# Attention's sums fetched ahead of the next head's loads, two-part head loads laid row first, and no maxima beyond the last round

## The diff under test

SyncE fetches the sums of a round in a step of its own, `fetch_sums`: for the second round of a head it stands ahead of the next head's loads, for the first round after `shift_rows`. VectorE inverts them after maximum number 27 in place of 47. The two-part loads (32 rows: 16 dimensions in 2 parts) take the dimension as outer and the part as inner index, so that rows of the two parts alternate; the single-part loads of `q_high` fill every second row to match. In the round before the last, the 20 maxima that belong to a round past the end are neither computed nor reduced.

```diff
-INVERSE_AT = 47
+INVERSE_AT = 27
...
-                    def head_rows(which, first, n, h, tokens):
-                        return parts[which, first:first + n, ds(h * HD, HD), tokens]
+                    def head_rows(which, part, h, tokens):
+                        return parts[which, part, ds(h * HD, HD), tokens]
+
+                    def both_rows(which, h, tokens):
+                        return parts[which, 0:2, ds(h * HD, HD), tokens].rearrange("s d c -> d s c")
...
-                            sp.dma_start(q[0:32, :], head_rows(0, 0, 2, h, mine)).then_inc(sem("high_loaded"), 16)
-                            sp.dma_start(q[32:48, :], head_rows(0, 1, 1, h, mine)).then_inc(sem("high_loaded"), 16)
-                            sp.dma_start(q[48:64, :], head_rows(0, 0, 1, h, mine)).then_inc(sem("high_loaded"), 16)
-                            sp.dma_start(k[0:32, :], head_rows(1, 0, 2, h, everything)).then_inc(sem("high_loaded"), 16)
-                            sp.dma_start(k[32:64, :], head_rows(1, 0, 2, h, everything)).then_inc(sem("high_loaded"), 16)
+                            sp.dma_start(q[0:32, :], both_rows(0, h, mine)).then_inc(sem("high_loaded"), 16)
+                            sp.dma_start(q[32:64:2, :], head_rows(0, 1, h, mine)).then_inc(sem("high_loaded"), 16)
+                            sp.dma_start(q[33:64:2, :], head_rows(0, 0, h, mine)).then_inc(sem("high_loaded"), 16)
+                            sp.dma_start(k[0:32, :], both_rows(1, h, everything)).then_inc(sem("high_loaded"), 16)
+                            sp.dma_start(k[32:64, :], both_rows(1, h, everything)).then_inc(sem("high_loaded"), 16)
...
+                    def fetch_sums(it):
+                        sp.wait_ge(sem("o_saved"), it + 2)
+                        sp.dma_start(sm[:, :], osb[HD:P:32, :]).then_inc(sem("sums_loaded"), 16)
+
                     def finish(it):
                         h, half, n = it // 2, it % 2, it + 1
-                        sp.wait_ge(sem("o_saved"), n + 1)
-                        sp.dma_start(sm[:, :], osb[HD:P:32, :]).then_inc(sem("sums_loaded"), 16)
                         sp.wait_ge(sem("inverted"), n)
...
                     def head(h):
                         b = h % 2
+                        if h:
+                            fetch_sums(2 * h - 1)
                         if h < H - 1:
...
                         if h:
                             finish(2 * h - 1)
                         shift_rows(2 * h + 1, b, 1)
+                        fetch_sums(2 * h)
                         finish(2 * h)
...
                         def next_maximum(m):
                             which, later = maximum_of(m)
-                            if last:
+                            if last or later and it == ROUNDS - 2:
                                 return
-                            if half == 0 and later and which == 0 and it < ROUNDS - 2:
+                            if half == 0 and later and which == 0:
                                 pe.wait_ge(sem("high_loaded"), QM // 2 * (it + 4))
...
-                    def next_maxima(it, invert_at):
+                    def next_maxima(it, invert_at, more=True):
...
-                            reduce_slot(slot0, turn_of(m), which, phase)
+                            if more or not later:
+                                reduce_slot(slot0, turn_of(m), which, phase)
                             if m == invert_at:
                                 invert(it)
...
-                    with dve.Fori(1, ROUNDS - 1) as it:
+                    with dve.Fori(1, ROUNDS - 2) as it:
                         next_maxima(it, INVERSE_AT)
+                    next_maxima(ROUNDS - 2, INVERSE_AT, more=False)
```

More of the change, by code:

```diff
@@ L1464, in load_rest @@
                                 at = slice(x * ROW_TILE + r * HD, x * ROW_TILE + (r + 1) * HD)
-                                sp.dma_start(q_rest[at, b, :], head_rows(0, q, 1, h, mine)).then_inc(sem("rest_loaded"), 16)
-                                sp.dma_start(k_rest[at, b, :], head_rows(1, k, 1, h, everything)).then_inc(sem("rest_loaded"), 16)
+                                sp.dma_start(q_rest[at, b, :], head_rows(0, q, h, mine)).then_inc(sem("rest_loaded"), 16)
+                                sp.dma_start(k_rest[at, b, :], head_rows(1, k, h, everything)).then_inc(sem("rest_loaded"), 16)
                     def shift_rows(event, b, half):
@@ L1509, in _ @@
                         head(h)
+                    fetch_sums(ROUNDS - 1)
                     finish(ROUNDS - 1)
@@ L1691, in attend_round @@
                             if 4 * kt + 3 == MAX_AT and not last:
-                                turn_maxima(slot0 + turn_of(MAX_AT) + 1, it + 2)
+                                turn_maxima(slot0 + (turn_of(MAX_AT) + 1 if it < ROUNDS - 2 else turn_of(MAXES - AHEAD)), it + 2)
                             if kt:
@@ L1752, in next_maxima @@
                             if m == MAX_AT:
-                                save_rows(slot0, turn_of(m) + 1, it + 1, phase)
+                                save_rows(slot0, turn_of(m) + 1 if more else turn_of(MAXES - AHEAD), it + 1, phase)
                     for m in range(MAXES):
```

## The program it belongs to

```
qkv = jnp.einsum('bsd,ed->bse', x, w_qkv)
qkv = qkv.reshape(b, s, 3, H, HD).transpose(2, 0, 3, 1, 4)
q, k, v = (qkv[0], qkv[1], qkv[2])
...
scores = jnp.einsum('bhsd,bhtd->bhst', q, k) * SCALE
attn = jax.nn.softmax(scores, axis=-1)
out = jnp.einsum('bhst,bhtd->bhsd', attn, v)
```

## Where the time went without the edit

| what | before |
|---|---|
| median of 3 executions | 4380.26 us |
| profiled execution, own time | 4381.42 us |
| its span | 4379.6 us |
| TensorE busy | 3947.7 us (90%) |
| VectorE busy | 3370.7 us (77%) |
| ScalarE busy | 2496.7 us (57%) |
| VectorE idle ahead of the reciprocal, until sums have come | 141.3 us, 16 times, 67.8 of it in the last |
| TensorE waiting for VectorE's maxima (L1610), 1600 to 4100 us | 74.1 us, 41 times |
| 18 loads of the next head issued, one head | 2670.8 to 2686.2 us |
| ScalarE's copy to `osb`, same head | 2672.90 us, 0.60 us long |
| fetch of the sums issued, same head | 2686.20 us |
| granted TensorE clock, 2700.5 to 2715 us | 0.76 |
| granted TensorE clock, 2584 to 2667.7 us | 1.00 |
| GpSimd's memsets, copies and additions at attention's start | end at 1238 us |

### One profiled run, no edit

How to read it: one execution, slowest core, us unless ns; L and a number is a source line. 1 busy time by engine, 2 the same in 40 slices (tenths; PEclk the granted TensorE clock), 3 DMA queues, 4 the chain that set the end, 5 groups by cost and what they waited for, 6 DMA issues and landing times. The chain is left out here.

```text
span 4379.6 us, 76697 instructions
## 1 busy us (share of the span) xinstructions
PE 3947.7 (90%) x25968; PEld 1547.7 (35%) x25968; DVE 3370.7 (77%) x5768; ACT 2496.7 (57%) x4666; POOL 349.6 (8%) x401
## 2 busy tenths in 40 slices
PE   8984898878569999999999999999999999999878
PEld 5643565545312222222222222222222222224546
DVE  3258544247879999999999999999999999992416
ACT  1143122112307787877877877877877877885202
POOL 0013210011630000000000000000000000000001
PEclk9997998879859999999999999999999999999979
DMA  2000002621300000000000000000000000001371
GB/s 93 0 0 0 0 0 115 238 108 44 122 20 23 29 6 27 26 8 26 22 13 26 17 17 28 9 22 30 5 26 30 5 26 27 8 5 53 121 296 39
DMA packets 84190, 187.62 MB, mean 43 GB/s; under 512 B 19128, under 2 KB 44248, under 8 KB 80904
## 3 DMA queue, kind: packets, MB, share of 16 engines
q1 hardware_dynamic: 83976, 184.35, 11.9%
HBM read 162.39 MB, written 17.04 MB: 41 GB/s over the span
## 5 line engine op out<-in xcount | busy, mean ns | idle before, releaser
L1724 DVE TENSOR_REDUCE mp<-ps 128x1 f32<-128x512 f32 x4116 | 2553.7, 683 | 97.7 <-PE ps L1610 81.1
L1529 ACT ACTIVATE pb<-ps 128x512 f32<-128x512 f32 x4096 | 2115.4, 603 | 668.6 <-PE ps L1675 668.6
L1610 PE MATMUL ps<-k_high,q_high 64*128 64x512 bf16 x4116 | 1457.4, 391 | 136.9 <-DVE mp L1724 80.3
L1675 PE MATMUL ps<-q_high,k_high 64*128 64x512 bf16 x4096 | 1325.5, 382 | 0.0
L1670 PE MATMUL ps<-q_rest,k_rest 35*128 35x512 bf16 x4096 | 1236.3, 382 | 0.0
L1630 PE MATMUL ps<-pb,vst 128*32 128x512 f32 x8200 | 1106.6, 612 | 0.7 <-ACT pb L1529 0.7
L1670 PEld LDWEIGHTS ps<-q_rest,k_rest 35*128 35x128 bf16 x4096 | 306.9, 94 | 1005.2 <-ACT pb L1529 829.1
L1610 PEld LDWEIGHTS ps<-k_high,q_high 64*128 64x128 bf16 x4116 | 387.5, 94 | 741.7 <-DVE mp L1724 564.1
L1675 PEld LDWEIGHTS ps<-q_high,k_high 64*128 64x128 bf16 x4096 | 385.4, 95 | 102.5 <-issue 3.7
L243 ACT ACTIVATE hT<-ps,b 128x512 f32<-128x512 f32 x128 | 88.0, 687 | 312.1 <-PE ps L267 312.1
L1630 PEld LDWEIGHTS ps<-pb,vst 128*32 128x32 f32 x8200 | 162.2, 108 | 243.6 <-ACT pb L1529 200.3
(11 more groups left out here) (307 smaller groups left out, 2678.5 us busy)
## 6 DMA issues: line engine op xcount, KB each, us to landing
ring<-in_e_W SPq DMA_DIRECT2D x16, 2048.0 KB, 18.2
ring_again<-in_e_W SPq DMA_DIRECT2D x16, 2048.0 KB, 18.2
ring<-in_e_Wg SPq DMA_DIRECT2D x8, 2048.0 KB, 22.6
k_high<-qk_parts SPq DMA_DIRECT2D x64, 256.0 KB
ring_again<-in_e_Wg SPq DMA_DIRECT2D x8, 2048.0 KB, 22.5
qk_parts<-part SPq DMA_DIRECT2D x32, 384.0 KB, 2.6
k_rest<-qk_parts SPq DMA_DIRECT2D x64, 128.0 KB, 4.6
invb<-inverse_sums SPq DMA_DIRECT2D x32, 256.0 KB
```

What stands on the lines that cost most here:

```text
L1529: nc.scalar.activation(pb[:, (4 * kt + j) % PRING, :], ps[:, SC + j, :], ACT.Exp).then_inc(sem("exp_done"), 1)
L1610: nc.tensor.matmul(ps[:, bank(slot), :], q_high[rows, b, block:block + P], k_high[rows, b, c:c + CH], start=True, stop=True).then_inc(sem( ...
L1675: nc.tensor.matmul(ps[:, SC + j, :], k_high[r:r + ROW_TILE, b, keys], q_high[r:r + ROW_TILE, b, queries], start=False, stop=True).then_inc ...
L1724: nc.vector.tensor_reduce(mp[:, tile, c:c + 1], ps[:, MB + (k + phase) % MRING, :], AX.X, ALU.max).then_inc(sem("slot_used"), 1)
```

## Forecast, written ahead of the run

The prediction took attention's rounds to be paced by VectorE and TensorE together. Savings of 99.6 us for stalls, 21 us at attention's start and 2 us for left-out maxima made 123 us, so 4258 us, range 4250 to 4272.

## On the chip

The edit saved 2.8% of the run time.

The changed kernel takes 4258.71 us, the median of 4 executions (4257.89 to 4260.61), against 4380.29 us for the kernel before on the same chip: ratio 0.9719, 95% interval 0.9703 to 0.9734.

What follows compares the result with a forecast made beforehand.

Steps and rivals of the forecast that it cites:

- The stalls of heads 1 to 14: First rounds of these heads: VectorE stands still ahead of the reciprocal; removing this was claimed to save all 99.6 us.
- The wait comes from the fetch being queued behind the loads: Heads 1 to 14: the fetch of the sums queues behind the head's loads, so VectorE waits 4.83 us in one head.
- Two of sixteen engines: Attention's start: high loads with outer index 2 use two DMA engines; dimension outermost saves 21 us, 12 at worst.
- Dropping the last 20 maxima: Before the last round: without maxima a key tile takes 2.14 us in place of 2.5; five tiles save 2 us.
- The forecast's way to the other side: Sums late for the earlier reciprocal: 30 rounds stall by 7.1 us, start gain gone, 4492 us; chance of slower 0.01.
- the three terms: Savings claimed for the stalled rounds, attention's start and the left-out maxima: 99.6 + 21 + 2 = 123 us.
- stall term: First rounds of heads 1 to 14: the early fetch of the sums was claimed to save all 99.6 us.
- last term: Five key tiles without maxima before the last round, claimed to save 2 us.

## Review

### Why the prediction was right

The kernel went from 4380.3 to 4258.7 us, ratio 0.972. **The main cause is that the two-part loads of a head had an outer index of size 2 and so ran on two of the sixteen DMA engines.** With the loads alone laid row first (the dimension as outer, the part as inner index) the kernel took 4263.6 us where the old one took 4382.7: 119.2 us of some 122. It paid in two places: the sums that VectorE waits for were stuck behind these loads, and so was the whole of TensorE at attention's start.

- *The stalls of heads 1 to 14 cost 99.6 us, and all of it comes back.* Right: 98.9 us between the two traces, 99.4 to 100.2 us in those of the other kernels without the stall. It was read as a difference of rounds (28 rounds in 2363.1 us less 28 of 80.84), not as the sum of the waits, which is 14 of about 4.9 us, 69 us. The other 30 us are the time behind each wait. In one head the clock granted from 2705 to 2712 us was 0.52 of 2.4 GHz, near its lower level of 1.2, after TensorE had stood idle for 4.85 us; its matmuls took 0.60 to 0.63 us in place of 0.38 or 0.39, and VectorE, short of blocks, waited another 2.4 us. Whoever adds up the waits of the profile forecasts 30 us too little.
- *The wait comes from the fetch being queued behind the loads.* Right for the kernel before, and half of the story. The prediction gave the stalls to the early fetch and the start to the new layout. In truth the stalls could be had three ways, each nearly whole: by the early fetch with the earlier reciprocal, 99.3 us; by the faster loads with the fetch still behind them, in the 119.2 us; and by doing the reciprocal 20 maxima later, one constant and no transfer touched, 100.3 us. The sum was right because each term was counted once, and the stalls can be won but once: the early fetch alone and the faster loads alone would add to 218.5 us, and the whole change brought 122.
- *Two of sixteen engines, by a DMA share of 0.12 at 52 GB/s.* Right. The share became 1.03 at 200 GB/s, and the first matmul moved from 1234.4 to 1213.5 us, 20.9 us against 21 forecast. The 200 GB/s of the forecast stood in none of the rows it used; two windows of the changed kernel show 161 and then 200 GB/s, so that this term came out closer than its grounds were. When the loads were cut into single parts of 16 rows in the old row order, it moved to 1215.3 us and the kernel took 4262.9 us: the size of the outer index did it, not the place of the rows. The packets of the DMA queue went from 83976 to 85320, up by 1344, which is one more for each of 14 further engines in 96 loads. A page of the Trainium skill, "DMA: Bandwidth & Descriptors", section "Why a DMA increments its semaphore by 16 and not by 1", gives the rule for the number of engines: the largest up to 16 that divides the size of the slowest index of both sides. These counts agree with it.
  By the same section of the Trainium skill the engines that a transfer on fewer than sixteen takes are the lowest-numbered ones; that would put the 4-row fetch of the sums on the very engines that were loaded. No row here shows which engines a transfer used, though a small store behind the old loads took 18.5 us until the next issue and 1.5 us elsewhere.
- *Dropping the last 20 maxima gives 2 us.* The mechanism was right, the size a little small: 2.6 us in the change, 2.7 alone. Five key tiles at 2.14 in place of 2.50 us are 1.8; the rest is the pause of 0.8 us that each ordinary round has over 32 tiles of 2.50 (80.84 less 80.0), when VectorE reduces the round's maxima and copies the rows. In that round TensorE no longer waits for it: the waits of 0.35 and 0.21 us for VectorE, which it has there in the kernel before, are not in the trace.
- *The forecast's way to the other side, sums still late for the earlier reciprocal and a stall in all 30 rounds, 4492 us, did not come.* The sums are fetched at 2604.9 us in one head of the changed kernel and no reciprocal inside a round waits. With the fetch moved ahead and the old loads kept, the 18.5 us in the queue fell to the store of the inverse sums instead, and cost nothing: the outputs were on their way about 36 us before the next were saved.

That the total, 4258.7 us, came within 1 us of the 4258 forecast is partly luck: the three terms measured 98.9, 20.9 and 2.6 us, 122.4, so that a stall term 0.7 too large made up for a last term 0.6 too small, and another 0.4 was given back between attention's start and its third round.

The rows on the clock behind a wait, in the kernel before: a window (stretch, length, busy per engine, clock, DMA share, GB/s), then TensorE's first matmul behind the wait and the first at full speed.

```profile
2705.00:2712.00 7.00, 5.71 (x26) 1.25 (x30) 5.09 (x9) 2.65 (x5) 0.00 (x0) 0.52 0.12 39
```
```profile
2706.29 0.61 PE L1610 MATMUL ps<-k_high,q_high 64*128 64x512 bf16 x1 [4.85 <-DVE mp L1724]
...
2712.68 0.39 PE L1670 MATMUL ps<-q_rest,k_rest 35*128 35x512 bf16 x1
```

### What to carry to other kernels

Before moving a transfer that comes late, look at the DMA share while it waits: a low share that stays flat (0.12 here) suggests that the queue ahead runs on few engines. Here an outer index of 16 in place of 2, or loads cut into pieces of 16 rows, cleared it for everything behind. A result that isn't needed soon can be consumed late: with the reciprocal 20 maxima later the outputs were on their way some 30 us before the next were saved, and one constant won as much as a new order of transfers. And price a stall by the lengths of stalled and unstalled rounds, not by the wait, since what followed the waits cost nearly half as much again (30 us beside 69).

### What the runs showed of the hardware that was not expected

- All sixteen engines busy doesn't mean equal bandwidth. From 1208 to 1213 us the kernel with the row-first loads alone moved 203 GB/s at a share of 1.01, the one with the loads cut into single parts 139 GB/s at 1.06, with rows of the same length. From the first issue to the first matmul these took 11.2 and 14.1 us. Why is open.
- A busy engine moved less when all sixteen were busy: two engines at a share of 0.12 moved 52 GB/s, 26 each, sixteen at 1.03 moved 200, about 12 each. So fanning out eight times as wide brought less than four times the rate. Over the whole execution the same 184.35 MB took the engines 11.9% of their time before and 14.3% with the row-first loads alone.
- Behind a wait of TensorE of 4.85 us the clock was low until about 2711 us in the head shown, and behind one of 5.01 us in the last stalled round it was 0.51 from 3719 to 3726 us; in the changed kernel, with waits of at most 0.4 us for the maxima, it stayed at 1.00 from 1384 to 3806 us.
